# Factoring the 288x64 matrix on its Gram matrix beside a 64x64 sign chain; condition products in four column strips

## The chip, the cores and the metric

The kernel runs on all 8 cores of one Trainium2 chip, each working alone. The metric is device time in microseconds of the slowest core. Each core holds one batch element (1024 tokens of 288 values) in full and writes 256 of its tokens; nothing passes between cores.

## The reference, cut to what matters

A token block `x` (2, 1024, 288) goes through a rotation and three transformer layers, each modulated by a condition vector of 288. The change concerns the rotation and the modulations' computation:

```python
U, _ = jnp.linalg.qr(P)                   # P 288x64
v = silu(cond) @ W.T + b                  # 64*63/2 values
A = skew-symmetric 64x64 from v;  R = expm(A)
z = x @ U
x = x + (z @ R - z) @ U.T
# for each of the 3 layers, from the same silu(cond):
mod = silu(cond) @ w_ada + b_ada          # 6 x 288 values: shift, scale, gate, twice
```

U is that of Householder reflections, so the sign of each of its columns depends on the running diagonal of the reduced P, and the kernel follows those signs.

## The kernel before, in words

`build` (end of the file) calls `rotate` first; then for each of three layers `attention`, `project_and_prepare` and `feed_forward`. Each stage is a block of five instruction queues (PE TensorE, DVE VectorE, ACT ScalarE, POOL GpSimd, SP SyncE for transfers); each queue runs in order, and waits on semaphores written out by hand set the order between them. A stage begins when all queues have left the one before.

`rotate` (L137 to L502) has one main loop of 64 steps, one row of the 64x288 matrix A (P transposed) a step:

- POOL (L261) copies one column of the identity, broadcast to 128x128, into `sel`.
- PE (L449) multiplies `sel` with the still active columns A[:, s:288] and so spreads row s over all partitions of the PSUM tile `psR` (128 rows, fp32, two passes).
- ACT squares and sums the row (L278), takes the root (L280) and makes the denominator (L283).
- DVE reads the sign of the lead (L336), forms all dot products with the row (L337), the scalars (L340 to L352), and updates A (L355, L358).
- Beside it, spread over the steps: the condition products (L458) with `silu` as one stationary column, 387 columns wide, three row chunks of 96 each, 8 loads of 1161 columns with their results added to the bias by DVE on one partition (L369) and sent by SP to a scratch in memory (L211); the 18 stages of the matrix exponential (L437, DVE L312 to L318) at the last steps; z = P^T x (L469, ACT L287); and two fillers (L474), 128x128 products on the identity.

Then the tail: DVE builds the scaled strictly triangular part, PE and DVE invert I - N by five squarings (L482 to L402), UT (L489), M1T (L491), W2 (L493), eight token tiles (L499) added to x (L417), and the transposed modulations (L502) are copied to `fm` (L423).

SP's order before: P^T, condT, two weight loads with their biases, x, xT, P, the qkv weights of layer 0, then in turn a send and the next load; after the fourth send `rot` is read back, and after the last one the modulations in six transfers (L245).

The lines that set the width and the spreading of a step:

```python
pe.wait_ge(sel_ok, s + 2)
pe.wait_ge(upd, s + 1)
pe.matmul(psR[:, s:W], sel[:, :], A[:, s:W], start=True, stop=True)
```

Of the kernel before, what the change touches and what calls it, by code (L numbers as in the profile page):

```python
# [24 lines left out]
F32 = mybir.dt.float32  # L25
# [6 lines left out]
P = 128  # L32
# [98 lines left out]
NCOND = 8  # L131
CC = -(-(RD * RD + MODS) // (3 * NCOND))
CW = 3 * CC
QR_UNROLL = 16


def rotate(nc, ctx, d, k, x, room, wqkv_in):  # L137
# [11 lines left out]
    W = C  # L149
    with ExitStack() as ph:  # L150
# [4 lines left out]
        silu = sb("silu", [96, 3, NB])  # L155
        wc = sb("wc", [96, 2, 3, CW])
        bc = sb("bc", [NB, 2, CW])
        rows = sb("rows", [NB, 2, CW])
# [11 lines left out]
        N1 = sb("N1", [RD, 2, RD])  # L170
        N1T = sb("N1T", [RD, 2, RD])
        ZT = sb("ZT", [RD, 2, RD])
        rinv = sb("rinv", [RD, RD])
        Pn = sb("Pn", [96, 3, RD])
        rinvT = sb("rinvT", [RD, RD])
        M1T = sb("M1T", [RD, RD])
        UT = sb("UT", [RD, C])
        W2 = sb("W2", [RD, C])
        zT = sb("zT", [RD, TOK])
        psR = ph.enter_context(nc.psum_tensor("r_psR", [P, 512], F32))  # L180
        psE = ph.enter_context(nc.psum_tensor("r_psE", [P, 512], F32))
        psF = ph.enter_context(nc.psum_tensor("r_psF", [P, 512], F32))
        psN = ph.enter_context(nc.psum_tensor("r_psN", [P, 3, 512], F32))
        psZ = ph.enter_context(nc.psum_tensor("r_psZ", [P, 2, 512], F32))
        last = [psZ[:, 0, :], psZ[:, 1, :], psN[:, 0, :], psN[:, 1, :], psN[:, 2, :]]
        z_mm, z_ok = sem("z_mm"), sem("z_ok")
        norm2, norm, sign1, dot, size, signed, along, front, denom, inverse, step = (sc[0:RD, i:i + 1] for i in range(11))
        loaded, xloaded, dv, row, size_ok, den_ok, sel_ok, nsq_ok, nrm_ok, upd, mm, dd, xo = (
            sem("loaded"), sem("xloaded"), sem("dve_self"), sem("row"), sem("size"), sem("denom"), sem("sel"), sem("nsq"), sem("nrm"),
            sem("updated"), sem("mm"), sem("dve_done"), sem("x_out"))  # L190
        nd, nm, fixed, c_in, sig_ok, silu_ok, c_mm, c_got, rot_in, mod_in = (
            sem("nd"), sem("nm"), sem("fixed"), sem("c_in"), sem("sig_ok"), sem("silu_ok"), sem("c_mm"), sem("c_got"), sem("rot_in"), sem("mod_in"))
        w_in = [sem(f"w_in{p}") for p in range(2)]
        sent = [sem(f"sent{p}") for p in range(2)]
# [3 lines left out]


        @block.sync  # L200
        def _(sp):
            def load(j, p):
                cols = bass.ds(j * CW, CW)
                sp.dma_start(wc[:, p, :, :], d["w_cond"][:, cols].rearrange("(a p) n -> p a n", p=96)).then_inc(w_in[p], 16)
                for b in range(NB):
                    sp.dma_start(bc[b:b + 1, p, :], d["b_cond"][:, cols]).then_inc(w_in[p], 16)

            def send(j, p):

                sp.wait_ge(c_got, 3 * (j + 1) + 2)  # L210
                sp.dma_start(mod_scr[:, bass.ds(j * CW, CW)], rows[:, p, :]).then_inc(sent[p], 16)  # L211

            sp.dma_start(pT[:, :], d["PT"]).then_inc(loaded, 16)
            sp.dma_start(condT[:, :, :], d["condT"]).then_inc(c_in, 16)
            for p in range(2):
                load(p, p)
            sp.dma_start(x[:, :, :], d["x"].rearrange("(t p) c -> p t c", p=P)).then_inc(xloaded, 16)
            sp.dma_start(xT[:, :, :], d["xT"].rearrange("(a p) n -> p a n", p=96)).then_inc(xloaded, 16)
            sp.dma_start(Pn[:, :, :], d["P"].rearrange("(a p) n -> p a n", p=96)).then_inc(xloaded, 16)
            load_qkv(sp, d, 0, room, wqkv_in)  # L220

            for p in range(2):
                sp.sem_inc(sent[p], 16)

            ROT_CHUNKS = -(-RD * RD // CW)
            for j in range(NCOND - 2):
                send(j, j % 2)
                load(j + 2, j % 2)
                if j == ROT_CHUNKS - 1:
                    for p in range(2):  # L230
                        sp.wait_ge(sent[p], 16 * (1 + (ROT_CHUNKS + 1 - p) // 2))
                    sp.dma_start(rot[:, 0, :], mod_scr[0:1, 0:RD * RD].rearrange("o (i j) -> (o i) j", i=RD)).then_inc(rot_in, 16)
            for p in range(2):
                send(NCOND - 2 + p, p)

            for p in range(2):
                sp.wait_ge(sent[p], 16 * (NCOND // 2 + 1))
# [11 lines left out]
        SELF = 7  # L249
        Z_FROM = 30  # L250
        EXPM_FROM = RD - 2 - (TERMS + SCALINGS + 1)
        CHUNK_END = (3, 6, 7)

        @block.gpsimd
        def _(pool):
            pool.memset(sel[:, :], 1.0).then_inc(sel_ok, 1)
            pool.wait_ge(sel_ok, 1)
            for s in range(0, RD):

                pool.wait_ge(row, s + 1)  # L260
                pool.tensor_copy(sel[:, :], ident[:, bass.ds(s, 1)].broadcast_to([P, P])).then_inc(sel_ok, 1)  # L261


            pool.wait_ge(upd, RD + 1)
            pool.wait_ge(fixed, RD)
            pool.affine_select(out=N1[:, 0, :], in_=A[0:RD, 0:RD], compare_op=ALU.is_gt, fill=0.0,
                               base=0, pattern=[[-1, RD]], channel_multiplier=1).then_inc(xo, 1)

        @block.scalar
        def _(act):  # L270
            act.wait_ge(c_in, 16)
            act.activation(sig[:, :, :], condT[:, :, :], ACT.Sigmoid).then_inc(sig_ok, 1)
            for i in range(0, RD // QR_UNROLL):
                for u in range(QR_UNROLL):
                    s = i * QR_UNROLL + u

                    act.wait_ge(row, s + 2)
                    act.activation(scr2[:, s:W], psR[RD:2 * RD, s:W], ACT.Square, accum_out=norm2).then_inc(nsq_ok, 1)  # L278
                    act.wait_ge(nsq_ok, s + 1)
                    act.activation(norm, norm2, ACT.Sqrt).then_inc(nrm_ok, 1)  # L280
                    act.wait_ge(nrm_ok, s + 1)
                    act.wait_ge(size_ok, s + 1)
                    act.activation(denom, size, ACT.Identity, scale=norm, bias=norm2).then_inc(den_ok, 1)  # L283
                    c, a = divmod(s - Z_FROM, 3)
                    if 0 <= c < CPB and a == 2:
                        act.wait_ge(z_mm, c + 1)
                        act.activation(zT[:, c * CH:(c + 1) * CH], psN[0:RD, c, :], ACT.Copy).then_inc(z_ok, 1)  # L287

        @block.vector
        def _(dve):  # L290
# [4 lines left out]
            def expm(stage):  # L295

                if stage == 0:
# [9 lines left out]
                    next(done), next(done)  # L307
                elif 1 <= stage <= TERMS + SCALINGS:
# [11 lines left out]

            dve.memset(A[:, :], 0.0).then_inc(dv, 1)
            dve.wait_ge(loaded, 16)
            dve.wait_ge(dv, 1)
            dve.tensor_copy(A[0:RD, 0:C], pT[:, :]).then_inc(upd, 1)
            dve.wait_ge(c_in, 16)
            dve.wait_ge(sig_ok, 1)
            dve.tensor_tensor(silu[:, :, :], condT[:, :, :], sig[:, :, :], ALU.mult).then_inc(silu_ok, 1)
            dve.sem_inc(c_got, 2)
            for i in range(0, RD // QR_UNROLL):
                for u in range(QR_UNROLL):  # L330
                    s = i * QR_UNROLL + u
# [14 lines left out]
                    if s:  # L346
                        dve.wait_ge(fixed, s)
# [1488 lines left out]
```

## Time and profile before

| | |
|---|---|
| three runs, us | 1507.47, 1509.64, 1533.8; median 1509.64 |
| profiled execution, us | 1509.74 |
| its span (slowest core, 4) | 1508.0 |
| spans of all cores | 1485.7 to 1508.0 |
| PE busy over the span | 1251.6 us, 83% |
| DVE / ACT / POOL busy | 887.3 / 665.4 / 272.3 us |

A span runs from a core's first to its last instruction; the time of the execution is 1.7 us longer than the span of its slowest core. Busy shares are means over stages with different limits, so a stage is read by itself. In a row of the timeline the first number is the start in us from the span's beginning, the second the duration; "x2" are instructions merged into one row (an fp32 product is two passes), and the square bracket is how long the engine stood idle before it and what released it. "96*1 96x387" is a product with 96 rows and 1 column stationary and 387 columns streamed.

### The profile page before, as it was taken

The numbers are of one execution on the slowest core, as the hardware profiler recorded it, in microseconds if no ns is written. First come the engines' busy times: TensorE is split into PE (matmuls) and PEld (weight loads), VectorE is DVE, ScalarE is ACT, GpSimd is POOL, SyncE is SP. The second block draws the span as 40 slices with busy tenths as digits, with TensorE's granted clock in tenths as the row PEclk, the third lists the DMA queues.
The fourth block names the chain that finished last, engine by engine and source line by source line (L and its number), as shares of the span: only waits on it lengthen the run. The fifth ranks groups of instructions, "written<-read, shape, count | busy, mean of one in ns | idle before, by whom it ended". The sixth has DMA issues, their size and how long they took to land. (4 is left out here: it accounts for less than half of the span.)

```text
span 1508.0 us, 20206 instructions; the slowest of 8 cores (1485.7 to 1508.0 us)
## 1 busy us (share of the span) xinstructions
PE 1251.6 (83%) x7383; PEld 793.8 (53%) x7383; DVE 887.3 (59%) x2026; ACT 665.4 (44%) x1066; POOL 272.3 (18%) x240
## 2 busy tenths in 40 slices
PE   4778877898989977889799877999999857869885
PEld 2333436544443356778689765545444346856444
DVE  4777858566768354765733556575768263462634
ACT  2333314255656723233234342566666623343463
POOL 1100105000010022560600121101010021065313
PEclk9999977799999977999899887798999978978698
DMA  7313100202202023202000002020202031002230
GB/s 201 73 37 73 37 1 8 53 16 60 50 7 53 1 103 145 83 0 83 1 0 1 1 1 56 5 53 5 52 7 51 1 110 63 1 22 48 50 109 10
DMA packets 21434, 65.26 MB, mean 43 GB/s; under 512 B 6890, under 2 KB 10946, under 8 KB 19416
## 3 DMA queue, kind: packets, MB, share of 16 engines
q1 hardware_dynamic: 19032, 60.43, 14.3%
q0 software_dynamic: 2304, 3.54, 1.0%
q8 instruction: 59, 0.97, 0.3%
q14 instruction: 39, 0.32, 0.1%
HBM read 42.54 MB, written 0.33 MB: 28 GB/s over the span
## 5 line engine op out<-in xcount | busy, mean ns | idle before, releaser
L1034 DVE TENSOR_REDUCE a_stats<-a_psM 128x1 f32<-128x512 f32 x520 | 330.6, 685 | 121.6 <-PE a_psM L1161 93.0
L899 ACT ACTIVATE a_shared<-a_psS 128x1024 f32<-128x1024 f32 (+1 forms) x320 | 285.0, 938 | 179.3 <-PE a_psS L1187 178.4
L1676 DVE TENSOR_TENSOR g_gl<-g_g,g_gh 128x512 fp32r<-128x512 f32 (+1 forms) x99 | 90.0, 913 | 181.7 <-ACT g_g L1644 181.5
L1161 PE MATMUL a_psM<-a_kh,a_qz 64*128 64x512 f32 x469 | 171.6, 491 | 15.6 <-DVE a_stats L1034 4.1
L1201 PE MATMUL a_psO<-a_shared,a_v 128*32 128x512 f32 (+1 forms) x1280 | 165.8, 592 | 0.8 <-ACT a_shared L899 0.7
L1187 PE MATMUL a_psS<-a_qr,a_kr 55*128 55x512 f32 (+1 forms) x640 | 153.3, 430 | 9.9 <-DMA a_qr<-a_mh 4.2
L1161 PEld LDWEIGHTS a_psM<-a_kh,a_qz 64*128 64x128 f32 x469 | 71.8, 196 | 152.6 <-DVE a_stats L1034 119.9
L1187 PEld LDWEIGHTS a_psS<-a_qr,a_kr 55*128 55x128 f32 x640 | 84.7, 201 | 43.0 <-ACT a_shared L899 23.9
L1643 ACT ACTIVATE g_gh<-g_psU,f_b1e 128x512 fp32r<-128x512 f32 (+1 forms) x63 | 41.5, 659 | 122.2 <-PE g_psU L1705 122.2
L1720 PE MATMUL g_psA<-f_W2H,g_gh 128*128 128x288 f32 x234 | 71.5, 306 | 16.3 <-DVE g_gl L1676 10.1
L449 PE MATMUL r_psR<-r_A,r_sel 128*128 128x288 f32 (+42 forms) x128 | 44.1, 427 | 45.5 <-DVE r_A L355 38.1
L278 ACT ACTIVATE r_scr<-r_psR 64x288 f32<-64x288 f32 (+31 forms) x64 | 24.4, 382 | 120.0 <-PE r_psR L449 120.0
L1720 PE MATMUL g_psA<-f_W2L,g_gh 128*128 128x288 f32 x234 | 70.7, 302 | 0.0
L1720 PE MATMUL g_psA<-f_W2H,g_gl 128*128 128x288 f32 x234 | 70.5, 301 | 0.0
L458 PE MATMUL r_psZ<-r_wc,r_silu 96*1 96x387 f32 x144 | 58.4, 496 | 7.5 <-DMA r_bc<-in_b_cond 7.5
L1643 ACT ACTIVATE g_gh<-g_psU,g_b1e 128x512 fp32r<-128x512 f32 x36 | 24.8, 689 | 84.4 <-PE g_psU L1705 84.4
L1034 DVE TENSOR_REDUCE a_stats<-a_psS 128x1 f32<-128x512 f32 x56 | 35.4, 682 | 40.8 <-PE a_psS L1155 33.3
L1720 PEld LDWEIGHTS g_psA<-f_W2H,g_gh 128*128 128x128 f32 x234 | 45.3, 194 | 21.0 <-DVE g_gl L1676 18.9
L1458 PE MATMUL p_ps<-early_wp,room 128*128 128x288 f32 x144 | 45.6, 483 | 12.9 <-DVE early_wp L1376 9.3
L1705 PE MATMUL g_psU<-f_XH,f_W1H 128*128 128x512 f32 (+1 forms) x126 | 41.1, 410 | 13.8 <-ACTq L1633 13.8
L1720 PE MATMUL g_psA<-g_W2H,g_gh 128*128 128x288 f32 x144 | 43.6, 303 | 10.1 <-DVE g_gl L1676 10.1
L474 PEld LDWEIGHTS r_psF<-ident 128*128 128x128 f32 x256 | 34.2, 194 | 33.0 <-issue 31.7
(322 smaller groups left out, 2490.2 us busy)
## 6 DMA issues: line engine op xcount, KB each, us to landing
r_wc<-in_w_cond SPq DMA_DIRECT2D x8, 1306.1 KB
f_raw<-in_w SPq DMA_DIRECT2D x5, 1728.0 KB, 8.0
f_raw<-in_w SPq DMA_DIRECT2D x6, 1296.0 KB, 10.4
room<-in_wqkv SPq DMA_DIRECT2D x3, 2304.0 KB, 11.0
a_qr<-a_qh SPq DMA_DIRECT2D x64, 72.0 KB
a_kr<-a_kh SPq DMA_DIRECT2D x64, 72.0 KB
a_qz<-a_qh SPq DMA_DIRECT2D x64, 36.0 KB
a_qr<-a_ql SPq DMA_DIRECT2D x32, 72.0 KB
```

Source lines behind the costliest of these rows:

```text
L449: pe.matmul(psR[:, s:W], sel[:, :], A[:, s:W], start=True, stop=True).then_inc(row, 1)
L458: r = pe.matmul(psZ[0:NB, (p + c) % 2, 0:CC], silu[:, f, :], wc[:, p, f, c * CC:(c + 1) * CC], start=(f == 0), stop=(f == 2))
L899: act.activation(probs[kt % 2][:, 2 * pr:2 * pr + 2, :], psS[:, 2 * pr:2 * pr + 2, 0:QW], ACT.Exp, scale=SCALE).then_inc(ex, 1)
L1034: r = dve.tensor_reduce(mx[:, h * TPW + t, c:c + 1], ps, AX, ALU.max)
L1161: r = pe.matmul(ps, qz[n % 2][rows, h % 2, t * P:(t + 1) * P], kh[unit % 2][rows, keys], start=True, stop=True)
L1187: r = pe.matmul(psS[:, h, 0:QW], kr[n % STACKS][rows, h // 2, kt * P:(kt + 1) * P], qr[n % STACKS][rows, h // 2, half * QW:(half + 1) * QW ...
L1201: r = pe.matmul(psO[HP * h:HP * (h + 1), 0:QW], v[:, kt, n * P + HP * h:n * P + HP * (h + 1)], probs[kt % 2][:, h, :], start=(kt == 0), st ...
L1458: r = pe.matmul(ps[:, n % 4, 0:C], o, wpg[:, q, :], start=(q == 0), stop=(q == QUADS - 1))
L1643: act.activation(gh[:, g % GS, :], psU[:, g % GS, 0:ch], func, bias=bias)
L1676: dve.tensor_tensor(gl[:, g % GS, :], g32[:, g % GS, :], gh[:, g % GS, :].bitcast(F32), ALU.subtract).then_inc(glow, 1)
L1705: r = pe.matmul(psU[:, g % GS, 0:ch], lhs, rhs, start=(a == 0), stop=(a == len(terms) - 1))
L1720: r = pe.matmul(psA[:, t, 0:C], lhs[:, h % GS, cols], rhs[e % 2][:, kt, :], start=(kt == 0 and a == 0), stop=(kt == KT - 1 and a == 2))
```

## The change

P (not its transpose) is loaded first and its Gram matrix P^T P formed on PE. The Gram matrix G stands beside the identity in a 64x128 tile; a step eliminates below the diagonal by one DVE instruction over 64 columns, so that at the end the right half holds the inverse of the triangular factor up to the diagonal's roots. The norms come from G's diagonal by ACT. The signs come from a second chain on A, the first 64 columns of P^T only, whose update is at most 63 columns wide. `sel` is built once for all 64 rows in four pieces. The weights are loaded in 6 rounds of 1548 columns in three buffers, the bias as a 97th row; silu stands in 32 columns (31 of them zero), and four products write four partition strips at once; ACT copies them out. The fillers are three, or one where other work stands, and none from step 59 on. The five squarings and UT go; the last product is three small ones. The fm copies move ahead of the x tiles, the transposed modulations to step 59. SP loads x and xT after the weights and the qkv weights last.

```diff
-NCOND = 8
-CC = -(-(RD * RD + MODS) // (3 * NCOND))
-CW = 3 * CC
+CC = 387
+LANES, ROUNDS = 4, 6
+NCOND, CW = ROUNDS, LANES * CC
+        MODS_AT = (8, 14, 20, 26, 34, 41)
+        EXPM_FROM = 30
+        Z_AT = (46, 47, 48, 51, 52, 53)
+        FM_AT = 59
         def _(sp):
+            sp.dma_start(Pn[:, :, :], d["P"].rearrange("(a p) n -> p a n", p=96)).then_inc(p_in, 16)
+            sp.dma_start(A[:, :], d["PT"][:, 0:RD]).then_inc(a_in, 16)
+            sp.dma_start(condT[:, :, :], d["condT"]).then_inc(c_in, 16)
+            for r in range(3):
+                load(r)
+            sp.wait_ge(c_mm, 1)
+            load(3)
+            for r in range(ROT_ROUNDS):
+                send(r)
+            sp.wait_ge(sent, 16 * LANES * ROT_ROUNDS)
+            sp.dma_start(rot[:, 0, :], mod_scr[0:1, 0:RD * RD].rearrange("o (i j) -> (o i) j", i=RD)).then_inc(rot_in, 16)
+            sp.wait_ge(c_mm, 2)
+            load(4)
+            sp.wait_ge(c_mm, 3)
+            load(5)
...
+            for r in range(ROT_ROUNDS, ROUNDS):
+                send(r)
...
         def _(act):
+            for s in range(LAST):
+                act.wait_ge(g_inv, s + 1)
+                act.activation(nrm[:, s:s + 1], psG[0:RD, s % 2, 0:1], ACT.Sqrt).then_inc(n_ok, 1)
+                act.wait_ge(n_ok, s + 1)
+                act.wait_ge(t_ok, s + 1)
+                act.activation(along[:, s:s + 1], elim[:, s:s + 1], ACT.Identity, scale=nrm[:, s:s + 1]).then_inc(tn_ok, 1)
+                if s - 4 in MODS_AT:
+                    r = MODS_AT.index(s - 4)
+                    act.wait_ge(c_mm, r + 1)
+                    act.activation(rows[:, r, :], psM[:, r % 2, 0:CC], ACT.Copy).then_inc(c_got, 1)
...
         def _(dve):
+            def gram_inverse(s):
+                dve.wait_ge(row_g, s + 1)
+                dve.reciprocal(inv_g[:, s:s + 1], psG[0:RD, s % 2, 0:1]).then_inc(g_inv, 1)
+            def gram_factor(s):
+                dve.wait_ge(g_inv, s + 1)
+                dve.wait_ge(upd_g, s + 1)
+                dve.tensor_scalar(elim[:, s:s + 1], G[:, s:s + 1], inv_g[:, s:s + 1], below[:, s:s + 1], ALU.mult, ALU.mult).then_inc(t_ok, 1)
+            def gram_update(s):
+                dve.wait_ge(t_ok, s + 1)
+                dve.wait_ge(n_ok, s + 1)
+                dve.scalar_tensor_tensor(out=G[:, s + 1:s + 1 + RD], in0=psG[0:RD, s % 2, 1:1 + RD], scalar=elim[:, s:s + 1],
+                                         in1=G[:, s + 1:s + 1 + RD], op0=ALU.mult, op1=ALU.add).then_inc(upd_g, 1)
...
+            for s in range(RD):
+                before, lead = s * SELF, psA[0:RD, 0:1]
+                dve.wait_ge(row_a, s + 1)
+                if s < LAST:
+                    dve.tensor_scalar(minus, lead, -1.0, None, ALU.mult).then_inc(dv, 1)
+                dve.tensor_scalar(signs[:, s:s + 1], lead, 0.0, -2.0, ALU.is_ge, ALU.mult).then_inc(dv, 1)
+                if s == LAST:
+                    break
+                dve.wait_ge(n_ok, s + 1)
+                dve.wait_ge(dv, before + 1)
+                dve.tensor_scalar(denom, lead, minus, nrm[:, s:s + 1], ALU.max, ALU.add).then_inc(dv, 1)
+                if s + 1 < LAST:
+                    gram_inverse(s + 1)
+                dve.wait_ge(dv, before + 3)
+                dve.reciprocal(inverse, denom).then_inc(dv, 1)
+                dve.wait_ge(upd_a, s)
+                dve.scalar_tensor_tensor(out=signed, in0=signs[:, s:s + 1], scalar=1.0, in1=A[:, s:s + 1],
+                                         op0=ALU.add, op1=ALU.mult).then_inc(dv, 1)
+                if s + 1 < LAST:
+                    gram_factor(s + 1)
+                dve.wait_ge(dv, before + 5)
+                dve.wait_ge(tn_ok, s + 1)
+                dve.tensor_scalar(step, signed, along[:, s:s + 1], inverse, ALU.add, ALU.mult).then_inc(xs, 1)
+                dve.wait_ge(xs, s + 1)
+                dve.scalar_tensor_tensor(out=A[:, s + 1:RD], in0=psA[0:RD, 1:RD - s], scalar=step, in1=A[:, s + 1:RD],
+                                         op0=ALU.mult, op1=ALU.add).then_inc(upd_a, 1)
+                if s + 1 < LAST:
+                    gram_update(s + 1)
...
+                expm(s - 1 - EXPM_FROM)
...
         def _(pe):
+            def spread_g(s):
...
+                pe.matmul(psG[0:RD, s % 2, 0:RD + 1], sel[:, s, :], G[:, s:s + RD + 1], start=True, stop=True).then_inc(row_g, 1)
+            def spread_a(s):
...
+                pe.matmul(psA[0:RD, 0:RD - s], sel[:, s, :], A[:, s:RD], start=True, stop=True).then_inc(row_a, 1)
...
+            for s in range(LAST):
+                spread_a(s + 1)
+                if s + 2 < LAST:
+                    spread_g(s + 2)
+                busy = False
+                for r, at in enumerate(MODS_AT):
+                    if at <= s < at + 3:
+                        busy, f = True, s - at
+                        if f == 0:
+                            pe.wait_ge(w_in[r % 3], 32 * (r // 3 + 1))
+                            if r >= 2:
+                                pe.wait_ge(c_got, r - 1)
+                        rows_in = 97 if f == 0 else 96
+                        for a in range(LANES):
+                            m = pe.matmul(psM[HP * a:HP * (a + 1), r % 2, 0:CC], silu[0:rows_in, f, :],
+                                          wc[0:rows_in, r % 3, f, a * CC:(a + 1) * CC],
+                                          start=(f == 0), stop=(f == 2))
...
+                expm(s - EXPM_FROM)
...
+                if s < FM_AT:
+                    keep(1 if busy else 3)
```

The tail after the loop, in the order of DVE: the diagonal of G by one instruction with a running sum, its root (ACT) and reciprocal, `scaled`, the diagonal of the signs, `rinvT`; M1T, XT and W2, each a product and a copy; the eight tiles of x as before.

## Rows read from the trace of the kernel before

**Rows 1.** Cores: span from first to last instruction, mean granted clock of TensorE.
```profile
core 4: 1508.0 us, clock 0.891
```

**Rows 2.** Busy time by stretch: its length, then each engine in us (instructions), clock.
```profile
core 4: us, PE busy (x) PEld busy (x) DVE busy (x) ACT busy (x) POOL busy (x), PEclk, DMA share, GB/s
4.00:205.00 201.00, 151.60 (x613) 67.14 (x613) 147.30 (x753) 72.02 (x261) 19.16 (x65) 1.00 0.32 79
205.00:231.70 26.70, 17.28 (x55) 10.38 (x55) 9.87 (x41) 0.00 (x0) 0.57 (x1) 0.54 0.01 1
...
500.00:1100.00 600.00, 520.21 (x3188) 384.82 (x3188) 332.25 (x528) 253.80 (x349) 116.29 (x50) 0.89 0.12 37
1100.00:1508.00 408.00, 324.46 (x2148) 208.51 (x2147) 206.47 (x384) 194.82 (x285) 95.34 (x83) 0.86 0.15 44
```

**Rows 3.** Timeline, one step: start, duration in us, engine, line, idle before and releaser.
```profile
102.26 0.48 DVE L355 SCALAR_TENSOR_TENSOR r_A<-r_psR,r_sc,r_A 64x260 f32<-64x260 f32 x1
...
102.88 0.68 PE L449 MATMUL r_psR<-r_A,r_sel 128*128 128x259 f32 x2 [0.88 <-DVE r_A L355]
...
103.49 0.81 PE L458 MATMUL r_psZ<-r_wc,r_silu 96*1 96x387 f32 x2
...
103.60 0.15 DVE L336 TENSOR_SCALAR r_sc<-r_psR 64x1 f32<-64x1 f32 x1 [0.61 <-PE r_psR L449]
...
104.23 0.52 PEld L474 LDWEIGHTS r_psF<-ident 128*128 128x128 f32 x4 [0.66 <-issue]
104.23 0.71 PE L474 MATMUL r_psF<-ident 128*128 128x128 f32 x4
104.34 0.39 ACT L283 ACTIVATE r_sc<-r_sc 64x1 f32<-64x1 f32 x1
104.34 0.27 DVE L345 TENSOR_SCALAR r_sc<-r_sc 64x1 f32<-64x1 f32 x1
104.53 0.20 DVE L348 TENSOR_SCALAR r_sc<-r_sc 64x1 f32<-64x1 f32 x1
...
105.19 0.48 DVE L355 SCALAR_TENSOR_TENSOR r_A<-r_psR,r_sc,r_A 64x259 f32<-64x259 f32 x1
```

**Rows 4.** L355's own instructions: ns min/median/max, first and last start.
```profile
L355 DVE SCALAR_TENSOR_TENSOR r_A<-r_psR,r_sc,r_A x64: 444/477/509, 11.7 to 204.2; 64x288 f32<-64x288 f32 x1, 64x287 f32<-64x287 f32 x1, 64x286 f32<-64x286 f32 x1, 64x285 f32<-64x285 f32 x1
```

**Rows 5.** Timeline of the opening: first load, its user, table load, first weights.
```profile
4.02 0.61 SPq L213 DMA_DIRECT2D r_pT<-in_PT  x1
...
6.37 0.30 DVE L324 COPY r_A<-r_pT 64x288 f32<-64x288 f32 x1 [1.91 <-DMA r_pT<-in_PT]
...
9.28 1.28 ACT L280 ACT_TABLE_LOAD   x1
...
16.20 1.45 PE L458 MATMUL r_psZ<-r_wc,r_silu 96*1 96x387 f32 x2 [7.47 <-DMA r_bc<-in_b_cond]
```

**Rows 6.** Timeline of the tail, to the first transfer of the attention.
```profile
210.34 0.47 PE L485 MATMUL r_psN<-r_ZT,r_N 64*64 64x64 f32 x2 [0.51 <-DVE r_N1T L398]
210.92 0.21 DVE L402 TENSOR_TENSOR r_ZT<-r_ZT,r_psN 64x64 f32<-64x64 f32 x1 [0.64 <-PE r_psN L485]
...
220.13 1.22 PE L493 MATMUL r_psN<-r_UT,r_M1T 64*64 64x288 f32 x2 [0.31 <-DVE r_M1T L411]
221.39 0.45 DVE L413 COPY r_W<-r_psN 64x288 f32<-64x288 f32 x1 [1.31 <-PE r_psN L493]
...
229.98 0.46 DVE L417 TENSOR_TENSOR x<-x,r_psN 128x288 f32<-128x288 f32 x1 [0.51 <-PE r_psN L499]
...
231.73 0.37 SPq L799 DMA_DIRECT2D a_bqk<-in_bqk  x1
```

**Rows 7.** Timeline: the exponential's DVE instruction; the weigh product.
```profile
199.16 0.27 DVE L318 SCALAR_TENSOR_TENSOR r_ex<-r_ex,r_psE 64x128 f32<-64x128 f32 x1
...
313.49 1.07 PE L1201 MATMUL a_psO<-a_shared,a_v 128*32 128x512 f32 x8
```

**Rows 8.** Busy time from the issue of the third weight load on; GB/s last.
```profile
41.38:50.00 8.62, 5.88 (x24) 2.63 (x22) 6.18 (x33) 3.11 (x12) 0.78 (x3) 1.00 0.69 159
```

More of the change, by code:

```diff
@@ L185, in rotate @@
[L185 to L194, printed above, removed]
-        block = ph.enter_context(nc.Block())
+        last = [psG[:, 0, :], psG[:, 1, :], psA[:, :], psM[:, 0, :], psM[:, 1, :]]
+        minus, denom, inverse, signed, step, diag, diag_inv, sign_d = (sc[:, i:i + 1] for i in range(8))
@@ new lines, in rotate @@
+        (fin, root, c_mm, c_got, z_mm, z_ok, mm, dd, tail, tail_mm, xs, xo) = (
+            sem("fin"), sem("root"), sem("c_mm"), sem("c_got"), sem("z_mm"), sem("z_ok"), sem("mm"), sem("dd"), sem("tail"),
+            sem("tail_mm"), sem("xs"), sem("xo"))
+        w_in = [sem(f"w_in{p}") for p in range(3)]
+        sent = sem("sent")
+        block = ph.enter_context(nc.Block())
+        ROT_ROUNDS = -(-RD * RD // CW)
+        LAST = RD - 1
+        MODS_AT = (8, 14, 20, 26, 34, 41)
+        EXPM_FROM = 30
@@ L200, in _ @@
+        STAGES = TERMS + SCALINGS + 1
+        Z_AT = (46, 47, 48, 51, 52, 53)
+        FM_AT = 59
         @block.sync
         def _(sp):
[L202 to L211, printed above, removed]
@@ L220, in _ @@
[L220 to L232, printed above, removed]
@@ L233, in _, with load, send @@
[L233 to L237, printed above, removed]
+            def load(r):
+                cols = bass.ds(r * CW, CW)
+                sp.dma_start(wc[0:96, r % 3, :, :], d["w_cond"][:, cols].rearrange("(a p) n -> p a n", p=96)).then_inc(w_in[r % 3], 16)
+                sp.dma_start(wc[96:97, r % 3, 0, :], d["b_cond"][:, cols]).then_inc(w_in[r % 3], 16)
+            def send(r):
+                sp.wait_ge(c_got, r + 1)
+                for a in range(LANES):
+                    at = r * CW + a * CC
+                    sp.dma_start(mod_scr[:, bass.ds(at, CC)], rows[HP * a:HP * a + 1, r, :]).then_inc(sent, 16)
@@ L272, in _ @@
             act.activation(sig[:, :, :], condT[:, :, :], ACT.Sigmoid).then_inc(sig_ok, 1)
[L273 to L287, printed above, removed]
+            for s in range(LAST):
[8 more added lines that the diff above has]
+                    act.activation(rows[:, r, :], psM[:, r % 2, 0:CC], ACT.Copy).then_inc(c_got, 1)
+                if s - 2 in Z_AT[2::3]:
+                    c = Z_AT.index(s - 2) // 3
+                    act.wait_ge(z_mm, c + 1)
+                    act.activation(zT[:, c * CH:(c + 1) * CH], psZ[0:RD, :], ACT.Copy).then_inc(z_ok, 1)
+            act.wait_ge(fin, 1)
+            act.activation(diag, diag, ACT.Sqrt).then_inc(root, 1)
         @block.vector
@@ L306, in expm @@
                     dve.tensor_copy(ex[:, 0, :, :], idb).then_inc(dd, 1)
-                    next(done), next(done)
-                elif 1 <= stage <= TERMS + SCALINGS:
+                elif 1 <= stage < STAGES:
                     q = stage - 1
@@ new lines, in _ @@
+            dve.wait_ge(dv, LAST * SELF + 1)
+            dve.wait_ge(fin, 3)
+            dve.scalar_tensor_tensor(out=scr[:, :], in0=signs[:, :], scalar=1.0, in1=ident[0:RD, 0:RD],
+                                     op0=ALU.mult, op1=ALU.mult, accum_out=sign_d).then_inc(tail, 1)
+            dve.wait_ge(tail, 1)
+            dve.scalar_tensor_tensor(out=rinvT[:, :], in0=scaled[:, :], scalar=sign_d, in1=scaled[:, :],
+                                     op0=ALU.mult, op1=ALU.add).then_inc(tail, 1)
@@ new lines, in _ @@
+            v = psF[:, P:P + NB * FT * 12].rearrange("p (b f l j k) -> p k l f j b", b=NB, f=FT, l=3, k=2)
+            dve.wait_ge(mm, STAGES + 1)
+            for l in range(3):
+                dve.tensor_scalar(fm[l][:, :, 0:4:2, 0], v[:, 0, l, :, :, 0], 0.0, None, ALU.add)
+            dve.wait_ge(tail_mm, 1)
+            dve.tensor_copy(M1T[:, :], psE[0:RD, 0:RD]).then_inc(tail, 1)
+            for l in range(3):
+                dve.tensor_scalar(fm[l][:, :, 1:4:2, 0], v[:, 1, l, :, :, 0], 1.0, None, ALU.add)
@@ new lines, in keep @@
+            def keep(n):
+                for _ in range(n):
+                    pe.matmul(psF[:, 0:P], ident[:, :], ident[:, :], start=True, stop=True)
+            pe.wait_ge(p_in, 16)
+            for f in range(3):
+                r = pe.matmul(psG[0:RD, 1, 0:RD], Pn[:, f, :], Pn[:, f, :], start=(f == 0), stop=(f == 2))
+            r.then_inc(gram, 1)
+            pe.wait_ge(made, 1)
+            spread_g(0)
+            pe.wait_ge(a_in, 16)
+            spread_a(0)
+            spread_g(1)
```

273 lines of the change are left out of this document (97 added, 176 removed).

## The prediction

> **What bounds the kernel now.** I read the views in this order: clock and span of the cores, busy time by stage, one step of the opening stage in time order, its tail, its start, and the DMA rows.
>
> The slowest core spans 1508.0 us [rows 1]; its profiled run took 1509.74 us, 0.1 us above the median shown (1509.64), so the sum is made against 1509.74. The change touches only the opening stage `rotate`, which ends when the attention's first transfer is issued at 231.7 us [rows 6]. The later 1276 us are untouched code.
>
> In that stage no engine is at its peak: from 4 to 205 us PE works 151.6 of 201 us and DVE 147.3, at a granted clock of 1.00; DMA is at 0.32 [rows 2]. The step in time order shows why: it is a chain through all engines [rows 3]. The A update (L355) ends at 102.74, PE starts 0.14 us later and spreads the row in 0.68 us, DVE starts at 103.60, goes through scalars one column wide, waits for ScalarE's norm (L283 0.39 us, L345) and the next update starts at 105.19. That is 2.93 us from update to update (102.26 to 105.19). 64 updates start between 11.7 and 204.2 us [rows 4]; behind step 0 alone PE waited 7.47 us for the first condition weights [rows 5]. Then a tail of 27.1 us, from 204.6 to 231.7, with the clock down at 0.54 [rows 2, 6]: the triangular inverse by squarings, four products, eight x tiles, the fm copies.
>
> **The new step.** T is when the spread A row reaches DVE; durations are from rows 3 unless said. Hand-over between dependent DVE instructions is 0.04 us, an independent one starts 0.07 before its predecessor ends, and one behind a two-scalar TENSOR_SCALAR 0.19 after that one's start (L345 to L348).
> - T: minus, 0.15 (L336, taken for every one-column instruction without a scalar operand); signs beside it.
> - T+0.19: denom, two scalars, 0.27, ends 0.46. Behind it at 0.38 the Gram inverse of the next step, 0.15.
> - T+0.50: reciprocal 0.15; signed beside it, ends 0.72.
> - T+0.65: Gram factor, two scalars; holds DVE until 0.84.
> - T+0.84: step, 0.27, ends 1.11.
> - T+1.15: update of A. L355 goes from 444 ns at 225 columns to 509 at 288 [rows 4], so 0.212 + 0.00103 a column: at the mean of 32 columns 0.245, ends T+1.395. Call that end U.
> - U to next T: for 259 columns it is 0.14 + 0.68 + 0.04. Two passes cost 0.47 at 64 columns and 1.22 at 288 at half clock [rows 6], 3.35 ns a column, so 1.67 ns at full clock; 227 columns fewer take 0.38 off: 0.48.
>
> Together 1.88 us a step, against 2.93. ScalarE is off this path: the norm now comes from the Gram diagonal, a step ahead (square root and scaling, some 0.6 us by L283 and one like it, end about T+1.35 of the step before; needed at T+0.19 and T+0.84).
>
> What has to hide: (a) the Gram update, 0.28 us by the same line at 65 columns, from U-0.07 to U+0.21; its spread row is back at about U+0.72 = next T+0.24, and is asked for at T+0.38. If it came late it would cost its lateness each step: 0.14 us of margin. (b) the exponential's instruction (L318, 0.27 [rows 7]) ends at U+0.42, before U+0.48. (c) PE: behind the A spread stand the Gram spread (U+0.35 to U+0.66), then three fillers (six passes; four take 0.71, so about 0.97) to U+1.56; the next spread is due at U+2.0. (d) in 18 steps four strips of 387 columns and one filler take the place of two of the fillers. The row that bears on them is the weigh product: eight passes of 512 columns on 32-column strips in 1.07 us [rows 7], where two passes of 387 alone take 0.81. With 1.07 as bound PE ends at U+0.6+1.07+0.3 = U+1.97: hidden. Where two guests meet (six steps with strips and exponential, three with z and exponential, and four DVE instructions at its start) I count 0.6 + 1.0 + 0.9 = 2.5 us in all.
>
> The Trainium skill (TensorEngine Tiling (Array Packing), Key Properties) says that changing the tiling mode drains TensorE, and that tiles of one mode run in parallel. The new PE queue changes form two or three times a step. If a change cost a whole pass the rule would speak against this change; it is the first rival below.
>
> **Start.** P is now first in SP's queue. The first load before was issued at 4.02 and used at 6.37 [rows 5]. Then Gram products (~0.6), copy 0.22, spread 0.5, inverse and factor 0.4: about 8.0. The first Gram update waits for ScalarE's square root, whose table load (1.28 us [rows 5]) comes after condT (third in SP's queue, about 7.6) and the sigmoid: 9.5. T(0) is about 10.0. The hole behind step 0 goes: the first strips are wanted at step 8 (about 27 us), and 1.78 MB need 4/3 x 8.6 = 11.5 us at most by the stretch of the third weight load (1.34 MB, 159 GB/s over 8.62 us [rows 8]).
> T(63) = 10.0 + 63 x 1.88 + 2.5 = 130.9.
>
> **SP's queue.** Load 4 stands behind three sends and the load of `rot`. The third send waits for ScalarE's copy beside step 23, about 55 us; four sends, their landing and `rot` put load 4 at 59, landed by 71 at the latest, wanted at step 34 (76). `rot` lands at about 61, wanted at 68. Load 5 lands by 81, wanted at 89; xT at 86, wanted at 98. The modulation rows are sent at about 97 and reloaded by 107, wanted at step 59 (122). The qkv weights follow there, 40 us ahead of the attention. All cost nothing, with 5 us as the smallest margin.
>
> **Tail.** From U(62) = 130.5: diagonal, root, reciprocal, scaled, sign, rinvT are six short hops, 1.9 us; two products of 64 columns 0.64 each with copies of 0.22; the 288-column product 1.22 + 0.17 and its copy 0.45 [rows 6]: 5.5 us. The eight x tiles are the old ones, 221.84 to 230.44 = 8.6 us at clock 0.5 [rows 6]. x is done at 144.6, and with no fm copies behind it the attention starts 0.9 later, 145.5. Gone from the tail are the five squarings and UT. From both sides: at full clock it would be 4 us less, with every hop at 0.64 3 us more.
>
> **Sum.** 231.7 - 145.5 = 86.2 us: 1509.74 - 86.2 = 1423.5, call it **1424 us**. The step is the wide term: not under 1.75 (Gram inverse and factor adding nothing to DVE's queue) and not over 2.10 (two waits on one instruction costing 0.07 three times), -8 to +14 us: 1412 to 1440.
>
> **Rivals.**
> 1. *Strips don't pack, or each change of form drains.* Against: the weigh row; and L474 starts within 0.07 of the end of a differently shaped L458 [rows 3]. For: L474's weight load did not run ahead of L458 as loads of one shape do. Four pairs of 0.81 are 3.24: PE ends at U+4.1, 2.1 late in each of 18 steps; by the slope of 1.67 ns it is 1.5. 27 to 38 us: about 1456. Chance 0.07. A drain of a pass at each change, as the page's rule would have it at worst, gives no more, since ordinary steps have 0.4 us spare.
> 2. *The granted clock drops in the loop.* The tail shows it at 0.54 once PE only answers [rows 2]. In the loop PE stays some 80% busy, as now (75%), and held 1.00 over the 7.5 us hole. At half clock the fillers take about 1.9 us and decide: some 0.3 us a step. About 1444. Chance 0.08.
> 3. *Transfers late.* If loads took twice the bound, load 4 would land 7 us late, and load 5 again 10: 1441. For: three initial loads stand in one queue. Against: the margins, and one load that was through in 8.6 us [rows 8]. Chance 0.05.
> 4. *Slower than before.* The granted clock of later stages is 0.86 and 0.89 with PE 80 and 87% busy [rows 2], so something beyond idleness lowers it. Should the earlier, denser opening lower it in the untouched 1276 us, it decides from 0.09 of those 1276 us on (115 us, the 86 eaten and 29 more): 1540. No row ties the stages together. Chance 0.02.
> 5. *It doesn't shorten the loop*: the Gram chain runs after the A chain rather than beside it, 0.7 (spread) + 0.15 + 0.27 + 0.28 a step on top, 3.3 us: 1509. The order of DVE's queue speaks against it. Chance 0.02.
>
> **How the numbers follow.** My forecast has 0.76. With its own range, rivals 2 and 3, the range 1408 to 1450 holds over 8 in 10. A measurement can tell about 2%, 30 us, from no change. All cases but 4 and 5 are faster by more: faster 0.96, same 0.02, slower 0.02.
>
> **What would show it.** A updates 1.8 to 2.0 us apart; DVE's wait for the A spread 0.4 to 0.5; the Gram row there before its reciprocal asks; strips of eight passes in about 1.0; clock 1.00 to about 128 us; no PE wait for weights; attention's first transfer at 140 to 152 us. Wrong: steps of 3 us or more where strips stand, a wait for w or rot, or a span after the stage that differs from 1276 by more than 10 us.

## The result, and the profile after

The changed kernel takes 1465.3 us (median of 4 runs, lowest 1462.1) against 1509.6 before: ratio 0.971, 95% interval 0.968 to 0.974. It is faster by 44 us, where 86 were forecast. The profiled run took 1465.64 us; its slowest core spans 1463.9 us. One of the four runs, at 1507.7, had a whole die at a lower clock and counts in the median only.

Where the difference lies is read from three rows of the slowest core in time order (columns as in [rows 3]: start, duration, engine, line, what it writes and reads).

```profile
11.50 0.28 DVE L381 SCALAR_TENSOR_TENSOR r_A<-r_psA,r_sc,r_A 64x63 f32<-64x63 f32 x1
...
170.45 0.21 DVE L381 SCALAR_TENSOR_TENSOR r_A<-r_psA,r_sc,r_A 64x1 f32<-64x1 f32 x1
...
185.31 0.36 SPq L810 DMA_DIRECT2D a_bqk<-in_bqk  x1
```

The last A update starts at 170.45 and the attention's first transfer is issued at 185.31, 46.4 us earlier than the 231.73 of [rows 6]. The first update starts at 11.5; T(0) = 10.0 and the 1.15 us behind it had put it at 11.15. So the span divides into:

| part | forecast, us | measured, us |
|---|---|---|
| up to the first A update | 11.15 | 11.5 |
| first to last A update | 119.1 | 159.0 |
| start of the last update to the attention's transfer | 15.3 | 14.9 |
| rest of the span | 1276.3 | 1278.6 |

The loop alone is 39.9 us too long. With the 2.3 us of the rest, that carries 1423.5 to 1465.7; the start (0.35 more) and the tail (0.4 less) cancel. The profiled run took 1465.64.

Next, the loop by stretches, slowest core (columns of [rows 2]; the number ahead of the DMA share is the granted clock).

```profile
4.00:40.00 36.00, 30.35 (x144) 21.85 (x144) 20.85 (x134) 9.61 (x32) 4.73 (x9) 1.00 0.70 157
40.00:80.00 40.00, 37.95 (x211) 23.12 (x210) 26.68 (x172) 9.24 (x38) 0.00 (x0) 0.85 0.41 97
80.00:120.00 40.00, 40.00 (x210) 28.23 (x210) 24.89 (x156) 6.92 (x29) 0.00 (x0) 0.50 0.42 98
120.00:160.00 40.00, 39.99 (x153) 23.94 (x153) 22.40 (x144) 7.82 (x31) 0.00 (x0) 0.50 0.17 61
```

From 80 to 160 us the clock is 0.50, TensorE's lower level (1.2 GHz), and PE is busy for all 80 us. DVE works 24.9 of 40. In the stretch before, [rows 2] had PE at 151.6 of 201 us and the clock at 1.00. The bound has moved from the chain through all engines to PE alone. One step shows how: first at the lower level, early in the loop.

```profile
15.78 0.27 DVE L381 SCALAR_TENSOR_TENSOR r_A<-r_psA,r_sc,r_A 64x61 f32<-64x61 f32 x1
...
16.29 0.47 PE L447 MATMUL r_psA<-r_A,r_sel 64*64 64x61 f32 x2
16.55 0.42 PE L441 MATMUL r_psG<-r_G,r_sel 64*64 64x65 f32 x2
16.79 0.15 DVE L358 TENSOR_SCALAR r_sc<-r_psA 64x1 f32<-64x1 f32 x1 [0.55 <-PE r_psA L447]
16.91 1.65 PE L452 MATMUL r_psF<-ident 128*128 128x128 f32 x6
17.97 0.27 DVE L381 SCALAR_TENSOR_TENSOR r_A<-r_psA,r_sc,r_A 64x60 f32<-64x60 f32 x1
...
18.49 0.47 PE L447 MATMUL r_psA<-r_A,r_sel 64*64 64x60 f32 x2
```

The update ends at 18.24, but PE takes up the next spread only at 18.49, when its six filler passes are through; 1.65 us of fillers, 0.47 and 0.42 of spreads, which overlap a little, fill the whole step. It lasts 2.20 us (16.29 to 18.49, and 15.78 to 17.97 by the updates). Now the same instructions near the end of the one stretch, from about 58 to 68 us, in which this core had the upper level in the loop.

```profile
64.83 0.25 DVE L381 SCALAR_TENSOR_TENSOR r_A<-r_psA,r_sc,r_A 64x40 f32<-64x40 f32 x1
65.23 0.28 PE L447 MATMUL r_psA<-r_A,r_sel 64*64 64x40 f32 x2 [0.19 <-DVE r_A L381]
65.42 0.30 PE L441 MATMUL r_psG<-r_G,r_sel 64*64 64x65 f32 x2
65.54 0.15 DVE L358 TENSOR_SCALAR r_sc<-r_psA 64x1 f32<-64x1 f32 x1 [0.27 <-PE r_psA L447]
65.65 0.94 PE L452 MATMUL r_psF<-ident 128*128 128x128 f32 x6
66.72 0.25 DVE L381 SCALAR_TENSOR_TENSOR r_A<-r_psA,r_sc,r_A 64x39 f32<-64x39 f32 x1
67.11 0.28 PE L447 MATMUL r_psA<-r_A,r_sel 64*64 64x39 f32 x2 [0.53 <-DVE r_A L381]
...
69.59 1.65 PE L452 MATMUL r_psF<-ident 128*128 128x128 f32 x6
```

From update to update it is 1.89 us, against the 1.88 of the forecast; the fillers take 0.94, against 0.97, and PE stands idle for 0.53 us until DVE is done. At 69.59 the same six passes take 1.65 again. At the lower level steps with strips last 2.80 us, with an exponential stage 2.62, with both 3.41; the six with z 3.24 to 3.86, the longest where a stage meets it.

One reading of the clock column needs care. It stands at 1.00 for the first 40 us here, where the fillers take 1.65 us. On core 3 it stands at 1.00 for the whole stage:

```profile
4.00:171.00 167.00, 160.12 (x744) 105.38 (x744) 99.77 (x637) 35.38 (x135) 4.73 (x9) 1.00 0.38 95
```

And these are all of its 258 filler passes (minimum, median, maximum in ns):

```profile
L452 PE MATMUL r_psF<-ident x258: 421/421/583, 12.6 to 168.3; 128*128 128x128 f32 x129
```

Not one ran at the upper level: on core 0 the same row begins at 275 ns, in the stretch where six passes take 0.94 us, and here the shortest is 421. So the column is no evidence ahead of the first fall or rise that it shows; durations of one form of pass tell the level everywhere. By these durations each core but core 3 had the upper level for one or two stretches in the loop, none much over 10 us, at times between 20 and 165 us; the loops of the eight cores took 155.8 to 162.5 us, the longest on core 3.

### The profile page after: what moved, and what is told of

Its sections match the earlier page's. It is cut to its first block and busy times, and to the rows that moved or that the text cites. A ratio compares the mean times of both kernels' runs of the same rounds, so it can differ in the third digit from the quotient of the medians.

```text
span 1463.9 us, 20335 instructions; the slowest of 8 cores (1443.1 to 1463.9 us)
## 1 busy us (share of the span) xinstructions
PE 1248.2 (85%) x7485; PEld 821.4 (56%) x7485; DVE 834.5 (57%) x1912; ACT 629.2 (43%) x943; POOL 257.9 (18%) x183
## 5 line engine op out<-in xcount | busy, mean ns | idle before, releaser
L1687 DVE TENSOR_TENSOR g_gl<-g_g,g_gh 128x512 fp32r<-128x512 f32 (+1 forms) x99 | 80.1, 811 | 188.6 <-ACT g_g L1655 186.3
L1654 ACT ACTIVATE g_gh<-g_psU,f_b1e 128x512 fp32r<-128x512 f32 (+1 forms) x63 | 41.5, 658 | 124.3 <-PE g_psU L1716 124.2
L452 PE MATMUL r_psF<-ident 128*128 128x128 f32 x258 | 74.2, 445 | 0.0
L452 PEld LDWEIGHTS r_psF<-ident 128*128 128x128 f32 x258 | 57.4, 313 | 23.1 <-issue 18.0
L279 ACT ACTIVATE r_nrm<-r_psG 64x1 f32<-64x1 f32 x63 | 10.3, 164 | 106.0 <-DVE r_inv_g L329 106.0
L873 POOL MEMSET a_qz<- 128x1024 f32 x4 | 3.7, 951 | 286.0 <-POOLq L79 286.0
L1731 PE MATMUL g_psA<-g_W2H,g_gh 128*128 128x288 f32 x144 | 43.6, 303 | 10.2 <-DVE g_gl L1687 10.2
```

What stands on the lines that cost most here:

```text
L279: act.activation(nrm[:, s:s + 1], psG[0:RD, s % 2, 0:1], ACT.Sqrt).then_inc(n_ok, 1)
L452: pe.matmul(psF[:, 0:P], ident[:, :], ident[:, :], start=True, stop=True)
L1654: act.activation(gh[:, g % GS, :], psU[:, g % GS, 0:ch], func, bias=bias)
L1687: dve.tensor_tensor(gl[:, g % GS, :], g32[:, g % GS, :], gh[:, g % GS, :].bitcast(F32), ALU.subtract).then_inc(glow, 1)
L1731: r = pe.matmul(psA[:, t, 0:C], lhs[:, h % GS, cols], rhs[e % 2][:, kt, :], start=(kt == 0 and a == 0), stop=(kt == KT - 1 and a == 2))
```

## The experiments

All runs but the two on the kernel before start from the changed kernel. "Loop" is the time from the first to the last A update.

**Without fillers.** The steps where PE decides should shrink if the fillers are the cost.

```diff
-                    keep(1 if busy else 3)
+                    keep(0)
```

> The changed kernel with no fillers at all in the main loop. Theory (TensorE runs at its lower level for most of the loop, six filler passes take 1.65 us there, and TensorE's own queue sets the step): an ordinary step falls from 2.20 to 1.92 us, the steps with strips from 2.80 to about 2.0, the loop (first to last A update) from 159 to about 131 us, and the time to about 1437 us. Rival (the step is set by the chain through VectorE anyway, or the fillers buy a clock that the stages behind need): loop unchanged or the gain given back after the stage, 1460 us or more.

Measured: 1434.9 us, ratio 0.952 (0.948 to 0.955); loop 133.4, attention at 159.6, rest 1276.6. This is the slowest core, 3, in time order:

```profile
19.67 0.27 DVE L381 SCALAR_TENSOR_TENSOR r_A<-r_psA,r_sc,r_A 64x59 f32<-64x59 f32 x1
20.09 0.44 PE L447 MATMUL r_psA<-r_A,r_sel 64*64 64x59 f32 x2 [1.41 <-DVE r_A L381]
20.32 0.43 PE L441 MATMUL r_psG<-r_G,r_sel 64*64 64x65 f32 x2
20.56 0.15 DVE L358 TENSOR_SCALAR r_sc<-r_psA 64x1 f32<-64x1 f32 x1 [0.43 <-PE r_psA L447]
21.74 0.27 DVE L381 SCALAR_TENSOR_TENSOR r_A<-r_psA,r_sc,r_A 64x58 f32<-64x58 f32 x1
```

The level is still the lower one (0.44 for a spread of 59 columns), but PE is idle 1.41 us a step and the step is 2.07 us early, 1.91 late in the loop. So the passes put there to keep the clock cost 30 us in this kernel (26 of them in the loop of the profiled cores, the rest in code that neither change touches), and the low level by itself costs a step only the slower spreads, some 0.1 to 0.2 us. Steps with strips are 2.07 too: there the strips' 1.5 us hide. What remains well above the chain is where two guests meet, 2.5 with strips and a stage, and where z's products of 512 columns stand: 2.5 to 2.8 with z alone, 3.0 with z and a stage.

**One filler in each step.**

```diff
-                    keep(1 if busy else 3)
+                    keep(1)
```

> The changed kernel with one filler in every step instead of three or one. Theory: an ordinary step has room for two passes at the lower level (spreads to 0.66 us after the update, passes to 1.4, next spread due at 2.0), so it falls to 1.92; the steps with strips (2.80) and with z (3.24) stay as they are: loop about 148 us, time about 1454 us. Rival (number of fillers doesn't matter): 1465 us.

Measured: 1455.3 us, ratio 0.966 (0.962 to 0.969), loop 152.2. Ordinary steps are those of the run without fillers (2.07 to 1.92); steps with strips or z are those of the changed kernel to a few hundredths (2.80, 3.41, 3.24 to 3.86), since their filler is the same one. Of the 26 us that all fillers cost the loop (159.0 to 133.4), 19 come from the single filler beside strips and z (152.2 to 133.4) and 7 from the two more in the other steps (10 on core 3, which had no stretch at the upper level).

**Wider fillers over 64 rows.** Two of 256 columns in place of three of 128, to bring back the level.

```diff
-                    pe.matmul(psF[:, 0:P], ident[:, :], ident[:, :], start=True, stop=True)
+                    pe.matmul(psF[:, P:P + 256], ident[0:RD, :], sel[:, 0:4, :], start=True, stop=True)
...
-                    keep(1 if busy else 3)
+                    keep(1 if busy else 2)
```

> The changed kernel with two fillers of 256 streamed columns in place of three of 128, and one beside other work. If fillers that stream more columns per weight load bring TensorE to its upper level and keep it there, an ordinary step is 1.9 us, the loop about 125 us and the time about 1431 us. Rival (the level stays low as with the 128-column fillers): four passes of 256 columns take 2.0 us, an ordinary step becomes about 2.6, the loop about 180 us and the time about 1485 us.

The transposed modulations move to the first columns of `psF`, here and in the run over 128 rows. Measured: 1491.2 us, ratio 0.989 (0.983 to 0.995), loop 186.7, ordinary steps 2.62. From 20 us on PE was busy without a gap, and no pass came near the upper level (slowest core, 2: two stretches in the columns of [rows 2], then all of its filler passes):

```profile
40.00:80.00 40.00, 40.00 (x153) 19.58 (x151) 21.71 (x140) 7.90 (x31) 0.00 (x0) 1.00 0.18 46
80.00:130.00 50.00, 50.00 (x203) 27.90 (x201) 27.27 (x173) 8.32 (x34) 0.00 (x0) 1.00 0.52 121
...
L452 PE MATMUL r_psF<-r_sel,ident x188: 627/631/792, 12.8 to 192.6; 64*128 64x256 f32 x188
```

A full queue did not raise the level here. Only cost was added.

**The kernel before, without its fillers.** Does the level hold there by itself?

```diff
-                    for _ in range(2):
-                        pe.matmul(psF[:, 0:P], ident[:, :], ident[:, :], start=True, stop=True)
```

> The kernel before without its two fillers a step. Theory (its upper level in the loop is owed to the fillers, but its queue had room, so only the 288-column spread pays): spread of two passes 0.68 becomes about 1.1, some 0.4 us in each of 62 steps, 1535 us. Rival (its clock is held by the spreads and the condition products alone): no change, 1509 us.

Measured: 1548.1 us, ratio 1.027 (1.023 to 1.030). Its loop grows from 192.5 to 233.1 us, 40 us where 25 were expected. Core 5 in time order:

```profile
59.89 0.50 DVE L355 SCALAR_TENSOR_TENSOR r_A<-r_psR,r_sc,r_A 64x276 f32<-64x276 f32 x1
60.53 1.25 PE L449 MATMUL r_psR<-r_A,r_sel 128*128 128x275 f32 x2 [0.91 <-DVE r_A L355]
61.72 1.45 PE L458 MATMUL r_psZ<-r_wc,r_silu 96*1 96x387 f32 x2
61.82 0.15 DVE L336 TENSOR_SCALAR r_sc<-r_psR 64x1 f32<-64x1 f32 x1 [1.19 <-PE r_psR L449]
63.43 0.49 DVE L355 SCALAR_TENSOR_TENSOR r_A<-r_psR,r_sc,r_A 64x275 f32<-64x275 f32 x1
```

The spread takes 1.25 us where [rows 3] has 0.68: the lower level, at which this core and three others ran their whole loops and the other four all but 3 to 21 us. Each step grows by about that 0.57, not by the 0.4 expected, and the six steps with z by 1.5 to 2.3, as there the condition product and z (two passes each, 1.45 and 1.97 us) leave the spread waiting in PE's queue. So in the kernel before the fillers earned 40 us, most of it because its wide spread stands in the chain and nearly doubles. The same instructions are worth plus 40 there and minus 30 in the changed kernel.

**The kernel before, 64 columns wide.** This leaves 224 of the 288 columns out of the factoring; the fillers stay.

```diff
-    W = C
+    W = RD
```

> The kernel before with its row spread, dot products and update cut to the first 64 columns of A; the other 224 columns are left out of the factoring, all else is as it was, two fillers a step included. If the narrow spread leaves TensorE at its upper level as the 288-column one did: the path loses 0.37 (spread), 0.23 (square) and 0.23 (update) us a step, 2.1 us a step, about 1457 us. If the narrow spread is what loses the level: spread 0.47, condition product 1.45, fillers 1.23, steps of 2.6 to 3.1 us, 1490 to 1510 us.

Measured: 1512.0 us, ratio 1.005 (1.002 to 1.008). On core 6, the slowest, steps are 2.25 us until about 67 us, and from there 2.8 to 3.4 (4.7 and more where z's products stand). PE around that point:

```profile
64.56 0.39 PE L449 MATMUL r_psR<-r_A,r_sel 128*128 128x44 f32 x2 [0.47 <-DVE r_A L355]
64.88 0.81 PE L458 MATMUL r_psZ<-r_wc,r_silu 96*1 96x387 f32 x2
65.62 0.71 PE L474 MATMUL r_psF<-ident 128*128 128x128 f32 x4
...
67.12 1.44 PE L458 MATMUL r_psZ<-r_wc,r_silu 96*1 96x387 f32 x2
68.48 1.22 PE L474 MATMUL r_psF<-ident 128*128 128x128 f32 x4
69.50 0.49 PE L449 MATMUL r_psR<-r_A,r_sel 128*128 128x42 f32 x2
```

On PE nothing else was changed (DVE's dot product and update are narrower too, and the step is shorter), and the upper level is lost, here at 67 us: the product goes from 0.81 to 1.44 us, the fillers from 0.71 to 1.22. The other cores lost it between 48 and 82 us. So the level of the kernel before was carried by two things, its fillers and the wide spreads that the change takes away.

**Wider fillers over all 128 rows.** As the third run, but with weights and columns that use every row of the array.

```diff
-                    pe.matmul(psF[:, 0:P], ident[:, :], ident[:, :], start=True, stop=True)
+                    pe.matmul(psF[:, P:P + 256], ident[:, :], ident[:, :].unsqueeze(1).broadcast_to([P, 2, P]), start=True, stop=True)
...
-                    keep(1 if busy else 3)
+                    keep(1 if busy else 2)
```

> The changed kernel with two fillers of 256 streamed columns as in the wide experiment, but over all 128 rows of the array instead of 64. If the rows that the fillers use are what brings the upper level: steps of 1.9 us, about 1431 us. If not: as with 64 rows, 2.6 us a step, about 1491 us.

Measured: 1428.8 us, ratio 0.949 (0.945 to 0.952), loop 124.2. Core 7, all filler passes, and a step in time order:

```profile
L452 PE MATMUL r_psF<-ident x188: 379/379/795, 13.5 to 130.9; 128*128 128x256 f32 x188
```

```profile
40.23 0.26 DVE L381 SCALAR_TENSOR_TENSOR r_A<-r_psA,r_sc,r_A 64x50 f32<-64x50 f32 x1
40.63 0.28 PE L447 MATMUL r_psA<-r_A,r_sel 64*64 64x50 f32 x2 [0.36 <-DVE r_A L381]
...
40.95 0.15 DVE L358 TENSOR_SCALAR r_sc<-r_psA 64x1 f32<-64x1 f32 x1 [0.28 <-PE r_psA L447]
41.05 1.13 PE L452 MATMUL r_psF<-ident 128*128 128x256 f32 x4
42.13 0.26 DVE L381 SCALAR_TENSOR_TENSOR r_A<-r_psA,r_sc,r_A 64x49 f32<-64x49 f32 x1
```

After three steps of 2.6 us the level rises at about 22 us and holds as long as there are fillers, up to 131 us; all eight cores rose, between 16 and 24 us, and the four executions took 1427.2 to 1429.8 us. A pass of 256 columns takes 379 ns in the median, against 631 over 64 rows at the lower level. The step is 1.90 us (42.13 - 40.23), PE waits 0.36 us for DVE.

**Four fillers of 128 columns**, two beside guests.

```diff
-                    keep(1 if busy else 3)
+                    keep(2 if busy else 4)
```

> The changed kernel with four fillers of 128 columns (two beside other work) in place of three (one): as many streamed columns over 128 rows as the two of 256, with twice the weight loads. If more streaming alone brings the upper level: first steps 2.6, then 1.9, about 1430 us. Rival (more passes only lengthen the queue at the lower level): 2.65 us a step in ordinary ones, 3.2 with strips, about 1495 us.

Measured: ratio 0.954 (0.946 to 0.962), five executions from 1426.9 to 1457.0 us. The profiled one took 1455.2; its core 0 is read first. There three steps take 2.6 us and the later ordinary ones 1.92 down to 1.82 (up to 2.4 where guests meet); the loop is 124.3 (11.6 to 135.9). The first steps, and the first ones after the rise:

```profile
17.82 2.08 PE L452 MATMUL r_psF<-ident 128*128 128x128 f32 x8
20.44 1.77 PE L452 MATMUL r_psF<-ident 128*128 128x128 f32 x8
22.51 1.16 PE L452 MATMUL r_psF<-ident 128*128 128x128 f32 x8
```

One filler more a step than in the changed kernel raises the level, and eight passes then take 1.16 us where six took 1.65. Core 4 of that run, the slowest, lost the level again at step 31, and from there to the end of z its steps took 2.6 to 4.3 us:

```profile
80.00:130.00 50.00, 50.00 (x253) 35.02 (x253) 25.15 (x157) 7.41 (x30) 0.00 (x0) 0.50 0.27 75
```

Its loop is 160.3 us. Core 6 did the same, and cores 3, 5 and 7 lost the level for 3 to 34 us and got it back. The bet has a losing side on a core that doesn't hold the level.

**Guests spread out.** The run without fillers, with the exponential's stages kept off the strips' steps and z as 12 products of 256 columns in place of six of 512 (the lines that split z are left out here).

```diff
-        EXPM_FROM = 30
-        Z_AT = (46, 47, 48, 51, 52, 53)
+        STAGE_AT = [s for s in range(30, 63) if not any(a <= s < a + 3 for a in MODS_AT)][:STAGES]
+        Z_AT = (46, 47, 48, 49, 50, 51, 54, 55, 56, 57, 58, 59)
...
-                    keep(1 if busy else 3)
+                    keep(0)
```

> No fillers, the 19 stages of the exponential moved off the steps that carry strips, and z in twelve products of 256 columns, one a step, in place of six of 512. Theory (TensorE's queue is late only where two guests meet or a product is 512 wide): the steps of 2.5 and 3.0 us seen without fillers fall to 2.0 to 2.15, the loop from 133 to about 127 us, the time from 1435 to about 1429 us. Rival (those steps are long for another reason, VectorE or ScalarE): 1435 us.

Measured: 1430.9 us, ratio 0.949 (0.946 to 0.953), loop 126.9, no step over 2.44. The 6.5 us gained on the run without fillers are the meetings and the 512-column products that it took apart.

**Both.** Spread guests with the fillers of 256 columns over 128 rows.

> The two 256-column fillers over 128 rows together with the even spreading of the exponential and z. If both gains hold beside each other: steps of 1.85 to 1.9 throughout but for the first five, the loop from 124 (fillers alone) to about 120 us, time about 1425 us. Rival (with z halves in place of fillers the level falls and the fillers' passes double): 1435 us or more.

Measured: ratio 0.944 (0.941 to 0.947), the profiled run 1421.4 us. The row of its A updates (core 2):

```profile
L381 DVE SCALAR_TENSOR_TENSOR r_A<-r_psA,r_sc,r_A x63: 209/243/275, 11.7 to 131.1; 64x63 f32<-64x63 f32 x1, 64x62 f32<-64x62 f32 x1, 64x61 f32<-64x61 f32 x1, 64x60 f32<-64x60 f32 x1
```

The loop is 119.4 us (131.1 - 11.7), the best of all kernels here, and within 0.3 of the 119.1 forecast for the change itself. So the chain was forecast well for a TensorE that holds its upper level and meets no two guests at once. That the sums agree to 0.3 is luck: ordinary steps run from 1.92 down to 1.82 instead of staying at 1.88, and the excess stands in other steps than those for which the forecast had 2.5 us (2.63 in the second, before the level rose).

The ratio rests on the two shortest of five executions (1420.0, 1421.4, 1449.0, 1466.8 and 1495.0 us). In the third and fourth, two and three cores spanned 1447 to 1465 us at a mean clock of 0.856 to 0.868, while their neighbours stood at 1400 to 1419 and 0.89 to 0.90. Core 4 of the four-filler run, which lost the level in the loop, has the same marks (1453.5 us, 0.868), but no trace of those two is kept, so that theirs was lost there too is not shown. The run with spread guests and no fillers took 1428.3 to 1431.9 us in all of its four executions.

## Why the prediction was wrong

**The step that failed** is the cover of PE's work in "What has to hide", (c) and (d): three fillers "about 0.97" and strips "hidden". Both stood on TensorE keeping the upper level, and I let the kernel before vouch for that: PE 75% busy, clock 1.00. After the change PE is busier still, and the level is gone. The two runs on the kernel before show what had carried it there: 288-column spreads and two fillers a step, each of them needed, for without either one the level goes. The change takes 224 columns off every spread and puts one narrow Gram spread and one filler in their place. At the lower level the fillers are 1.65 us, and PE's queue, not the chain, sets the step.

**Rival 2 was this mechanism, at 0.08, and priced too low.** "The fillers take about 1.9 us and decide: some 0.3 us a step" is right for ordinary steps: 2.20 against 1.88. It leaves out the steps with guests. The 62 intervals between updates on core 0, each less 1.88, sum to 42.4 us, of which 2.5 were in the forecast: 31 of up to 2.25 us, three with strips at the upper level among them, give 6.8; 10 with a stage at about 2.62 give 7.3; 9 with strips at 2.80 and over give 8.8; 6 with strips and a stage at 3.41 give 9.2; 6 with z give 10.3. Half of the intervals carry five sixths of the excess, so the rival's 1444 was 21 us short as well. The evidence against it was weak in two ways. A clock that held over a pause of 7.5 us would say nothing of a loop with other passes. And the column's 1.00 at the opening was no evidence, nor had the upper level held over that pause: right behind it [rows 5] have the condition product's two passes (L458) at 1.45 us where [rows 3] have the same two at 0.81. The kernel before began at the lower level and rose only at about 23 us. The two rows stand side by side and I did not compare them.

**What held.** The chain: 1.89 against 1.88 where the level was up. From the update's end (65.08) to DVE's next start (65.54) it is 0.46 us, against 0.48; 0.27 of it is idle, not 0.4 to 0.5, as the Gram update fills the rest. T(0): 10.2 against 10.0. The Gram row (a): DVE waited for it once, 0.7 us at the start, so rival 5 fell. The loads: strips' weights, `rot` and the modulation rows all came in time, though SP's queue ran later than worked out (the last modulation rows were sent at 122.4 in place of about 97, in a loop that was itself later); rival 3 fell. The tail: 14.9 us from the last update's start, against 15.3 (from its end 14.7 against 15.0). The rest: 1278.6 against 1276.3, within the 10 allowed, and 1276.6 in the run without fillers, so rival 4 fell.

**The strips pack**, so rival 1 fell. Eight passes of 387 columns, in the two states of the changed kernel:

```profile
50.91 1.52 PE L478 MATMUL r_psM<-r_wc,r_silu 96*32 96x387 f32 x8
...
63.76 0.86 PE L478 MATMUL r_psM<-r_wc,r_silu 96*32 96x387 f32 x8
```

At the upper level they take 0.86 us, hardly more than two passes alone (0.81 in [rows 3]). The Trainium skill (TensorEngine Tiling (Array Packing), Key Properties) says that different tiles can execute in parallel, and the trace agrees, with 0.86. Its other rule, that a change of tiling mode drains TensorE, would have cost at each of two or three changes a step; where the level is up the step is 1.89 with them, so here they cost nothing that the chain shows.

**What stays open.** Core 0 of the changed kernel rose at about 58 us and fell at about 68; core 3 never rose, with the same instructions. In the four-filler run all eight cores rose, and five lost the level again. What tips a core was not settled. That 128 rows raised the level and 64 did not rests on one pair of kernels, in which the moving data differ too. So the runs show what the lower level costs and which of these kernels hold the upper one, not why.

## What to carry to other kernels

Passes that only keep the clock up are a bet, and it has to be priced at both levels: they are free only if the step still covers them at half rate. Where the work beside them gets narrower, the level that they used to hold may go, and then they are the bound; the same fillers gave 40 us in one kernel and took 30 in the next. Before counting on a clock, compare the durations of one form of pass at the start, the middle and the end of the stretch, and not the clock column alone.

When a chain gets short, queue every guest at the lower level's price and let no two meet in one step. Here that is worth 6 us, and it took only another order of the same work.

## What the hardware showed that I had not expected

- The clock column reads 1.00 up to the first recorded change of level, even where passes run at half rate for 167 us (core 3: 421 ns a pass in the median).
- With 64-row fillers of 256 columns PE is busy for 50.00 of 50 us and stays at the lower level for the whole loop of 187 us, while the same over 128 rows rise in some four steps, with PE less full afterwards (31.3 of 35 us).
- The low level itself is cheap for a chain of narrow products: some 0.15 us a step (loop 133.4 without fillers against 124.2 with the level up), as a spread takes 0.44 us (59 columns) where it took 0.28 at the upper level (50 columns).
